# Moving the first weight copy, the second half of the feed-forward rounding and the attention sums' banks in an eight-core transformer block

## The chip, the cores and the metric

The kernel runs on the 8 cores of one Trainium2 chip. The metric is the device time in microseconds of the slowest core. Each core has TensorE (PE), VectorE (DVE), ScalarE (ACT), GpSimd (POOL) and SyncE (SP), which work from instruction streams of their own and meet at semaphores, an SBUF of 128 partitions, and a PSUM of eight banks of 512 fp32 values per partition, called banks 0 to 7 here.

## The reference

Two sequences of 2048 tokens and 256 channels go through two attention layers and a feed-forward layer with weights and activations rounded in blocks of 16 to fp4:

```python
x = L0_attn_hidden
x = x + _layernorm(_L0_attn_ref(_layernorm(x), norm1_w, norm2_w, ...))
x = x + _layernorm(_L0_ffn_ref(_layernorm(x), w_gate, w_up, w_down))

# _L0_attn_ref
x = x + global_latent_attn(rmsnorm(x, norm1_w), g_wq, g_kv_down, g_k_up, g_v_up, g_wo)   # causal, all keys
x = x + local_gqa_attn(rmsnorm(x, norm2_w), l_wq, l_wk, l_wv, l_wo)                      # causal, window of 64
# both: 16 query heads, 4 key heads of 16 channels, rope, q and k scaled to unit length, softmax

# _L0_ffn_ref
gate, y = fp4_linear(x, w_gate), fp4_linear(x, w_up)
return fp4_linear(silu(gate) * y, w_down)      # fp4_linear rounds both operands
```

## The kernel before, in words

Four cores share a sequence of 2048 tokens. Each has two chunks of 256 tokens, one early and one late, so that the causal work is even: four own tiles of 128 tokens and one halo tile with the 64 tokens ahead of each chunk. No core waits for another: each computes the keys and values of all earlier tokens itself, in 14 past tiles (8 fixed, 6 in three slots).

**Opening.** The first layer's norm is folded into the weights. fold(0) (L561) multiplies the latent down projection and w_q (tile w, from g_wq) with a centring matrix; fold(1) makes key and value weights. ScalarE (w1_copy, L925) and VectorE (take_w1, L1107, its instruction L1109) copy the products back, and qkv(i) (L583, matmuls L590) waits for all three copies (w1_done). moments (L1111, instructions L1118 to L1124) are the means and variances of xb's tokens, which root (L941) needs; rotate_tile (L1127), lengths (L1133), rot_step (L1488), root, unit_q (L1137) and unit_k (L1492) rotate and normalise, turn (L593, L599) transposes, and q_copy (L948) and k_copies (L1142) store the result.

**Attention of the first layer** is a list of 52 bursts (GLOBAL, L251, and the window's). scores(n) (L623, matmuls L655) fills four PSUM banks, two pairs of the three pairs 0-1, 2-3 and 4-5; exps(n) (L975, L982) takes the exponentials in two halves into one of three probs buffers; sums(m) (L725, matmuls L723) multiplies these with the values and adds into the accumulator `acc`, bank 6. SUMS puts the sums into chains (L261 to L265), which share `acc` one after the other: four chains of own tiles, six of the slots (flex), three of halos, one of fixed halo tiles, and six late ones. A chain's first sum waits in acc_free until VectorE has added the chain before it to SA, SB or SH (take_own L1184, take_past L1189 with L1212, take_late L1219). take_past needs two instructions of 512 columns a chain.

```python
if SUMS[m] in OPENING:
    after(pe, acc_free, chain_of(SUMS[m]))
```

Bank 7 serves the past tiles' keys (kv, turn_past) first, then the second layer: wo, turn_x1, qkv2, turn2. SHARED (L326) is the order of its users.

**Feed-forward weights.** In eight chunks of 544 columns VectorE takes the block maxima, the scale, its reciprocal, the scaled weight and two mask steps (round_weights, L1269, with L219 to L229), GpSimd subtracts twice and multiplies back (scale_weights, L1530, with L237 and L238), and VectorE transposes (turn_weights, L1285, L1289). They fill the time beside attention. The first gate and up products need six chunks, root1 and the feed-forward rounding all eight. centre_down (L1291) follows the last.

**The second layer and the feed-forward part** go item by item: item_quotients (L1241) divides the sums, wo (L785) projects, join (L1299) adds, then qkv2 (L812), rotate2, lengths2, root2 (L1008), unit_q2, unit_k2, turn2 (L823), window bursts, output (L835), norms, gate_up (L859), gate (L1054, ScalarE), rounding, turn_h and down. gate_up of the first items runs beside the last of attention.

**Order.** PLAN (L69) gives each step of each engine a number, and `planned` (L206) issues an engine's steps in the order of these numbers, once, when the program is written. The numbers are no times at run time: only the order and the semaphores count. keep_busy (L556) issues matmuls of `averages` (L559) whose result nobody reads; BUSY (L334) lists more of them.

## Time and profile before

| | us |
|---|---|
| median of 3 runs | 254.63 (253.56 to 255.32) |
| the profiled execution | 254.36 |
| its span, slowest core (core 0) | 252.8 |
| spans of the eight cores | 249.9 to 252.8 |
| TensorE busy on core 0 | 213.8 (85%) |
| VectorE busy | 176.4 (70%) |
| ScalarE busy | 152.2 (60%) |
| GpSimd busy | 106.4 (42%) |

The span runs from a core's first to its last instruction; the execution's own time has 1.56 us around it. Times in rows count from the start of the core's own span. A matmul of fp32 operands stands in the trace as two records, so the counts there are twice those of the program's order. PE is TensorE's matmuls, PEld its weight loads beside them.

### The profile page before, as it was taken

The numbers are of one execution on the slowest core, as the hardware profiler recorded it, in microseconds if no ns is written. First come the engines' busy times: TensorE is split into PE (matmuls) and PEld (weight loads), VectorE is DVE, ScalarE is ACT, GpSimd is POOL, SyncE is SP. The second block draws the span as 40 slices with busy tenths as digits, with TensorE's granted clock in tenths as the row PEclk, the third lists the DMA queues.
The fourth block names the chain that finished last, engine by engine and source line by source line (L and its number), as shares of the span: only waits on it lengthen the run. The fifth ranks groups of instructions, "written<-read, shape, count | busy, mean of one in ns | idle before, by whom it ended". The sixth has DMA issues, their size and how long they took to land.

```text
span 252.8 us, 6246 instructions; the slowest of 8 cores (249.9 to 252.8 us)
## 1 busy us (share of the span) xinstructions
PE 213.8 (85%) x2030; PEld 122.0 (48%) x2030; DVE 176.4 (70%) x414; ACT 152.2 (60%) x279; POOL 106.4 (42%) x126
## 2 busy tenths in 40 slices
PE   6698789999876878999999899988997846989773
PEld 5456545646332334665543355443464333667552
DVE  3337888775999877789896854555676777458850
ACT  2118446885666776777898657988656626144331
POOL 3058562573899660355486102111321181423710
PEclk9959999999999999999999999999999999799998
DMA  5999203700000000000000000000000000000001
GB/s 121 269 331 307 80 0 117 241 1 3 0 3 0 3 1 4 0 5 0 3 3 3 0 4 3 0 3 1 3 0 1 3 1 0 0 23 0 1 23 41
DMA packets 4783, 10.10 MB, mean 40 GB/s; under 512 B 464, under 2 KB 2448, under 8 KB 4624
## 3 DMA queue, kind: packets, MB, share of 16 engines
q1 hardware_dynamic: 4336, 9.19, 11.8%
q10 hardware_dynamic: 416, 0.52, 0.9%
q8 instruction: 17, 0.28, 0.4%
q14 instruction: 14, 0.11, 0.1%
HBM read 9.18 MB, written 0.52 MB: 38 GB/s over the span
## 4 chain that ended last, share of the span: by engine, by line
PE 51%; issue 13%; DVE 12%; ACT 12%; POOL 6%; DMA 3%; SPq 1%; ACTq 1%; DVEq 1%; POOLq 0%
PE PS L655 16%; PE PS L723 11%; PE PS L904 5%; PE PS L873 5%; ACT probs L982 5%; PE PS L590 3%; DMA xb<-in_xb 3%; PE PS L820 2%; POOL ARENA L237 2%; PE PS L800 2%; PE PS L611 2%; PE PS L846 2%; POOL x L1486 2%; ACT ARENA L1041 1%; DVE SH L1212 1%
## 5 line engine op out<-in xcount | busy, mean ns | idle before, releaser
L982 ACT ACTIVATE probs<-PS 128x1024 f32<-128x1024 f32 (+1 forms) x104 | 97.3, 987 | 32.9 <-PE PS L655 32.4
L723 PE MATMUL PS<-probs,vals 128*32 128x512 f32 (+3 forms) x496 | 55.1, 532 | 6.1 <-DVE SB L1212 3.7
L237 POOL TENSOR_TENSOR ARENA<-ARENA 128x544 f32<-128x544 f32 (+3 forms) x30 | 38.1, 1269 | 48.3 <-DVE ARENA L229 46.0
L873 PE MATMUL PS<-ffT,ARENA 128*128 128x352 f32 x64 | 21.5, 470 | 3.9 <-DVE ARENA L1397 3.3
L655 PE MATMUL PS<-q,kpast 32*128 32x256 f32 (+1 forms) x384 | 23.0, 360 | 1.6 <-ACT probs L982 1.2
L723 PEld LDWEIGHTS PS<-probs,vals 128*32 128x32 f32 (+1 forms) x496 | 11.2, 107 | 24.4 <-issue 22.6
L655 PEld LDWEIGHTS PS<-q,kpast 32*128 32x128 f32 x384 | 16.0, 184 | 12.1 <-issue 11.9
L655 PE MATMUL PS<-qsel,kpast 32*128 32x256 f32 (+1 forms) x288 | 17.3, 360 | 2.8 <-ACT probs L982 2.7
L655 PEld LDWEIGHTS PS<-qsel,kpast 32*128 32x128 f32 x288 | 12.0, 184 | 14.3 <-issue 14.2
L559 PE MATMUL PS<-averages 128*128 128x128 f32 x114 | 16.5, 298 | 1.4 <-POOL eps L1460 1.4
L238 POOL TENSOR_TENSOR ARENA<-ARENA 128x544 f32<-128x544 f32 (+3 forms) x15 | 16.6, 1108 | 2.1
L873 PEld LDWEIGHTS PS<-ffT,ARENA 128*128 128x128 f32 x64 | 11.3, 189 | 12.0 <-issue 7.3
L559 PEld LDWEIGHTS PS<-averages 128*128 128x128 f32 x114 | 15.4, 211 | 2.8 <-issue 2.2
L904 PE MATMUL PS<-ffT,ARENA 128*128 128x256 f32 (+1 forms) x48 | 13.8, 436 | 2.3 <-ACT ARENA L1080 2.3
L225 DVE SCALAR_TENSOR_TENSOR ARENA<-ARENA 128x544 f32<-128x544 f32 (+3 forms) x17 | 13.6, 799 | 0.9
L219 DVE TENSOR_REDUCE ARENA<-ARENA 128x34 f32<-128x544 f32 (+3 forms) x17 | 11.0, 645 | 3.1 <-PE PS L611 2.3
L904 PEld LDWEIGHTS PS<-ffT,ARENA 128*128 128x128 f32 (+1 forms) x48 | 9.5, 213 | 5.6 <-issue 4.3
L1060 ACT ACTIVATE ARENA<-PS 128x176 f32<-128x176 f32 (+1 forms) x12 | 4.4, 363 | 12.7 <-PE PS L873 12.7
L1541 POOL TENSOR_SCALAR small<-small 128x1 f32<-128x1 f32 x5 | 1.0, 204 | 26.0 <-ACT unit L987 25.9
L590 PE MATMUL PS<-w,ARENA 128*128 128x384 f32 x20 | 9.4, 644 | 2.8 <-DVE w L1109 2.8
L1547 POOL TENSOR_TENSOR rot<-rot,rot_s 128x320 f32<-128x320 f32 x5 | 4.3, 862 | 16.6 <-DVE rot_s L522 16.6
L519 DVE TENSOR_TENSOR rot<-qkv_s,rope 128x320 f32<-128x320 f32 x10 | 4.9, 490 | 7.7 <-ACT qkv_s L935 4.1
(153 smaller groups left out, 378.8 us busy)
## 6 DMA issues: line engine op xcount, KB each, us to landing
ARENA<-in_xkT SPq DMA_DIRECT2D x3, 512.0 KB, 11.3
ARENA<-in_xk SPq DMA_DIRECT2D x3, 512.0 KB, 12.0
ARENA<-in_w_gu SPq DMA_DIRECT2D x1, 1408.0 KB, 8.1
ARENA<-in_w_dn SPq DMA_DIRECT2D x1, 768.0 KB, 9.9
xb<-in_xb SPq DMA_DIRECT2D x1, 640.0 KB, 7.4
out<-xb SPq DMA_DIRECT2D x4, 128.0 KB, 1.7
w<-in_l_wqkv SPq DMA_DIRECT2D x1, 384.0 KB, 12.4
w<-in_g_wq ACTq DMA_DIRECT2D x1, 256.0 KB, 3.9
```

Of the source, the lines that this page charges most:

```text
L219: return v.tensor_reduce(s[:, 0, 0:nb], blocks(src), AXIS_X, ALU.max, apply_absolute_value=True)
L225: return v.scalar_tensor_tensor(out=blocks(x), in0=blocks(src), scalar=PRED, in1=s[:, 2, 0:nb].unsqueeze(2).to_broadcast([P, nb, FB]), op0 ...
L237: return eng.tensor_tensor(x, m, x, ALU.subtract)
L238: return eng.tensor_tensor(blocks(dst), blocks(x), s[:, 1, 0:nb].unsqueeze(2).to_broadcast([P, nb, FB]), ALU.mult)
L559: pe.matmul(PS[:, bank, 0:P], averages[:], averages[:], start=True, stop=True)
L590: last = pe.matmul(PS[:, QKV_BANK[i], 0:QKVC], xbT[:, i, k, :], w1[:, k, :], start=(k == 0), stop=(k == DC - 1))
L611: last = pe.matmul(PS[:, PAST_BANK, P * j:P * j + P], xkT[:, k, P * (lo + j):P * (lo + j + 1)], w1[:, k, D:QKVC], start=(k == 0), stop=(k ...
L655: mm = lambda dst, lhs, rhs, start, stop=True: pe.matmul(dst, lhs, rhs, start=start, stop=stop, skip_group_check=True)
L723: return pe.matmul(dst, lhs, rhs, start=start, stop=stop, skip_group_check=True)
L873: last = pe.matmul(PS[:, bank, 0:2 * QUARTER], zT[i % 2][:, k, :], wgu[:, k, 2 * QUARTER * q:2 * QUARTER * (q + 1)], start=(k == 0), stop= ...
L904: last = pe.matmul(PS[:, DOWN_BANK[i], 0:D], fhT[i % 2][0:fw, k, :], wdn[0:fw, k, :], start=(k == 0), stop=(k == len(FC) - 1))
L982: act.activation(probs[:, n % PBUFS, 2 * side:2 * side + 2, 0:w], PS[:, b:b + 2, 0:w], ACT.Exp, scale=SCALE).then_inc(exp_done, 1)
```

## The change

It puts nearly every step at a new number and rewrites three pieces of code.

- Opening: take_w1 stands ahead of the first moments on VectorE, and rotate_tile(0) ahead of the last. On ScalarE the first root stands behind the fourth qkv_copy, exps(0) ahead of root(4). scores(0) stands ahead of turn(1).
- keep_busy: qkv(0) loses its two calls, the second burst's scores its four; scores(0) issues five instead of eight, the first sum four instead of five, and BUSY loses its first entry (eight).
- Banks: chains 5, 7 and 9, every other flex chain, sum in bank 7; all others stay in bank 6. A chain's opening waits for the last chain before it in its own bank (bank_free), those in bank 7 for the past keys' last copies too. wo(0) waits until bank 7's last chain has been taken. take_past waits on acc_free for its own order.
- Weights: chunks 4 to 7 are rounded behind the slots' and halo bursts. In the order before, chunk 4 began among the last flex takes.
- On TensorE the fourth sum now stands behind kv(1), the fifth behind the seventh burst's scores, kv(3) ahead of the seventh sum, and wo(0), qkv2(1), turn2(1), output(0), turn_z(0), turn_z(1) and gate_up(0) change places with neighbours; SHARED follows.

The core of the diff. Of the table two steps are shown, and the new order of SHARED is left out.

```diff
--- before.py
+++ after.py
@@ PLAN @@
-    w1_copy=(11.46, 11.92),
-    take_w1=(11.81,),
+    w1_copy=(8.14, 8.56),
+    take_w1=(8.14,),
...
@@ -266,6 +267,16 @@
 OPENING = [SUMS[0]] + [SUMS[SUMS.index(b) + 1] for b in CHAINS[:-1]]
 
+
+SUM_BANK = [7 if c in range(len(OWN_CHAINS) + 1, len(OWN_CHAINS) + 2 * SLOTS, 2) else 6 for c in range(len(CHAINS))]
+
+
+def bank_free(burst):
+
+    c = chain_of(burst)
+    return max([n + 1 for n in range(c) if SUM_BANK[n] == SUM_BANK[c]], default=0)
+
+
 def chain_of(burst):
 
     m = SUMS.index(burst)
...
-BUSY = [(8, 19), (3, 20), (6, 20), (2, 20), (7, 20), (4, 20)]
+BUSY = [(3, 20), (6, 20), (2, 20), (7, 20), (4, 20)]
 
 def build(nc, t, out):
@@ -435,7 +446,9 @@
         factor = [take([FN]) for _ in range(3)]
 
-        acc = PS[:, 6, :]
+        def acc_of(burst):
+            return PS[:, SUM_BANK[chain_of(burst)], :]
+
         CENTRED = (5, 3)
         QKV_BANK, TURN_BANK, PAST_BANK = (0, 1, 2, 3, 4), (7, 5, 7, 7, 7), 7
         MID_BANK = (7, 7, 7, 7, 4)
@@ -582,7 +595,6 @@
 
             def qkv(i):
                 if i == 0:
-                    keep_busy(2, 4)
                     pe.wait_ge(w1_done, 3)
                 if i in (0, 1, 3):
                     pe.wait_ge(xbT_in[(i + 1) // 2], 16)
@@ -626,7 +638,7 @@
                 if kind == "own":
                     if n == 0:
 
-                        keep_busy(8, 6)
+                        keep_busy(5, 6)
                         pe.wait_ge(masks_in, 16)
                         pe.wait_ge(own1["qkv_out"], 4)
                     tiles = own_tile(a, o) + 1
@@ -636,7 +648,6 @@
                     tiles = own_tile(1, o) + 1
                     if n == 1:
                         pe.wait_ge(own1["qkv_out"], 5)
-                        keep_busy(4, 4)
                     pe.wait_ge(own1["q_out"], tiles)
                     pe.wait_ge(own1["k_out"], 2 * tiles)
                 elif kind in ("flex", "flexh"):
@@ -726,7 +737,7 @@
                 kind, a, o, k = SUMS[m]
                 n = AT["halo", 0, o, 0] if kind == "halo1" else AT[SUMS[m]]
                 if m == 0:
-                    keep_busy(5, 6)
+                    keep_busy(4, 6)
                 pe.wait_ge(exp_done, 2 * (n + 1))
                 pr = probs[:, n % PBUFS, :, :]
                 rows = lambda h: slice(VW * h, VW * (h + 1))
@@ -745,7 +756,10 @@
                     pe.wait_ge(own1["k_out"], 2 * 2)
 
                 if SUMS[m] in OPENING:
-                    after(pe, acc_free, chain_of(SUMS[m]))
+                    after(pe, acc_free, bank_free(SUMS[m]))
+                    if SUM_BANK[chain_of(SUMS[m])] == PAST_BANK:
+                        pe.wait_ge(past["k_out"], 2 * len(GROUPS))
+                acc = acc_of(SUMS[m])
                 opens, ends = SUMS[m] in OPENING, SUMS[m] in CHAINS
                 if kind in ("own", "flex", "fixed"):
                     tile = KT + own_tile(a, k) if kind == "own" else FIXED + OWN * a + k if kind == "flex" else k
@@ -792,6 +806,7 @@
                     pe.wait_ge(mix_own[blk][o], 2)
                 if n == 0:
                     pe.wait_ge(late_in, 64)
+                    pe.wait_ge(acc_free, max(c + 1 for c in range(len(CHAINS)) if SUM_BANK[c] == MID_BANK[0]))
                 if n > TOGETHER:
                     pe.wait_ge(exp_done, 2 * LAST_GLOBAL + 2)
                 elif n != 1:
@@ -1184,6 +1199,7 @@
             def take_own(n):
                 blk, o = n % 2, n // 2
                 v.wait_ge(pv_mm, summed(CHAINS[n]))
+                acc = acc_of(CHAINS[n])
                 v.tensor_copy(SO[blk][:, o, :], acc).then_inc(acc_free, 1)
 
             def take_past(n):
@@ -1191,6 +1207,9 @@
                 kind, s, o, k = PAST_CHAINS[n]
                 count = len(OWN_CHAINS) + n + 1
                 v.wait_ge(pv_mm, summed(PAST_CHAINS[n]))
+
+                v.wait_ge(acc_free, count - 1)
+                acc = acc_of(PAST_CHAINS[n])
                 if kind == "hh":
                     v.tensor_copy(SH[:].rearrange("p b t -> p (b t)"), acc).then_inc(acc_free, 1)
                     kept["SH"] = count
@@ -1220,6 +1239,7 @@
 
                 kind, a, o, k = LATE_CHAINS[n]
                 v.wait_ge(pv_mm, summed(LATE_CHAINS[n]))
+                acc = acc_of(LATE_CHAINS[n])
                 if kind == "fixed":
                     v.wait_ge(acc_free, kept["S", o])
                     v.tensor_tensor(SO[1][:, o, :], acc, SO[1][:, o, :], ALU.add).then_inc(acc_free, 1)
```

**VectorE, opening.** From the last centring step on; `w<-PS` is take_w1's copy, BN_STATS and BN_AGGR are the moments, `rot` is rotate_tile. Before:

```order
L1105 SCALAR_TENSOR_TENSOR x1T<-first,x1T 128x128
L1118 BN_STATS stats<-xb 128x6 x2
L1121 BN_AGGR mv<-stats 128x2 x2
L1118 BN_STATS stats<-xb 128x6 x2
L1121 BN_AGGR mv<-stats 128x2 x2
L1109 COPY w<-PS 128x256
L1118 BN_STATS stats<-xb 128x6
L1121 BN_AGGR mv<-stats 128x2
L1124 TENSOR_SCALAR small<-mv 128x5
L519 TENSOR_TENSOR rot<-qkv_s,rope 128x320
```

After:

```order
L1120 SCALAR_TENSOR_TENSOR x1T<-first,x1T 128x128
L1124 COPY w<-PS 128x256
L1133 BN_STATS stats<-xb 128x6 x2
L1136 BN_AGGR mv<-stats 128x2 x2
L1133 BN_STATS stats<-xb 128x6 x2
L1136 BN_AGGR mv<-stats 128x2 x2
L532 TENSOR_TENSOR rot<-qkv_s,rope 128x320
L535 TENSOR_TENSOR rot_s<-qkv_s,rope 128x160 x2
```

The copy passed two pairs of moments (four tiles), and the first rotation passed the fifth tile's.

**VectorE, from the halo chain's take on.** `SH<-PS` takes the halo chain and adds the slots' halos; rows of ARENA with 544 or 34 columns are a weight chunk's rounding (their line numbers are one higher after the change); `x<-x,PS` is join. Before:

```order
L1195 COPY SH<-PS 128x512
L225 SCALAR_TENSOR_TENSOR ARENA<-ARENA 128x544
L1303 TENSOR_TENSOR x<-x,PS 128x256 x2
L228 TENSOR_SCALAR ARENA<-ARENA 128x544
L1308 TENSOR_SCALAR small<-small 128x1 x2
L229 TENSOR_SCALAR ARENA<-ARENA 128x544
L219 TENSOR_REDUCE ARENA<-ARENA 128x34
L1212 SCALAR_TENSOR_TENSOR SH<-PS,first,SH 128x256 x4
L221 TENSOR_SCALAR ARENA<-ARENA 128x34
L223 RECIPROCAL ARENA<-ARENA 128x34
L225 SCALAR_TENSOR_TENSOR ARENA<-ARENA 128x544
L1212 SCALAR_TENSOR_TENSOR SH<-PS,first,SH 128x256 x2
```

After:

```order
L1214 COPY SH<-PS 128x512
L1323 TENSOR_TENSOR x<-x,PS 128x256 x2
L1328 TENSOR_SCALAR small<-small 128x1 x2
L1231 SCALAR_TENSOR_TENSOR SH<-PS,first,SH 128x256 x6
L1277 STREAM_TRANSPOSE tok<-SH 128x256
L1255 RECIPROCAL inv_tok<-tok 128x8
L1256 TENSOR_TENSOR divided<-tok,inv_tok 128x2x4x16
L1259 STREAM_TRANSPOSE mix<-divided 128x64 x2
L532 TENSOR_TENSOR rot<-qkv_s,rope 128x320
L535 TENSOR_TENSOR rot_s<-qkv_s,rope 128x160 x2
L1338 TENSOR_REDUCE ms_q<-unit 128x20
L1344 TENSOR_SCALAR vals<-qkv_s,small,first 128x4x16
```

The rounding of chunks 4 and 5 no longer stands between the joins and the halo takes; quotients and the second layer's first rotation follow at once.

**TensorE, the last item of the second layer.** `PS<-packed` and `PS<-qsel,kown` are the edge burst's scores, `PS<-probs,vals` sums, `PS<-ffT,ARENA` gate_up (L873 before, L888 after), `PS<-first,ARENA` turn_z, `PS<-wo,mix` wo(4). Before:

```order
L873 MATMUL PS<-ffT,ARENA 128x352 x2
L655 MATMUL PS<-packed 128x256 x4
L655 MATMUL PS<-qsel,kown 64x128 x8
L723 MATMUL PS<-probs,vals 32x512 x4
L800 MATMUL PS<-wo,mix 128x256 x2
L856 MATMUL PS<-first,ARENA 128x128 x2
L723 MATMUL PS<-probs,vals 32x4x64 x4
```

After:

```order
L871 MATMUL PS<-first,ARENA 128x128 x2
L666 MATMUL PS<-packed 128x256 x4
L666 MATMUL PS<-qsel,kown 64x128 x8
L734 MATMUL PS<-probs,vals 32x512 x4
L888 MATMUL PS<-ffT,ARENA 128x352 x2
L815 MATMUL PS<-wo,mix 128x256 x2
L734 MATMUL PS<-probs,vals 32x4x64 x4
```

gate_up(0) moved from ahead of the edge scores to between the sum and wo(4); turn_z(0) came down from ahead of the last local burst's scores, and turn_z(1) left the place behind wo(4).

## Rows read from the trace of the kernel before

**Rows 1.** The cores: span, mean granted TensorE clock.

```profile
core 0: 252.8 us, clock 0.976
...
core 2: 251.0 us, clock 0.977
...
core 4: 250.0 us, clock 0.993
```

**Rows 2.** The page, part 2: granted TensorE clock in 40 slices of 6.32 us.

```profile
PEclk9959999999999999999999999999999999799998
```

**Rows 3.** Timeline, core 0, opening: start, us, engine, line, operation, count, idle before.

```profile
7.17 1.99 PE L574 MATMUL PS<-w,x1T 128*128 128x256 f32 x8
...
10.65 0.75 DVE L1118 BATCH_NORM_STATS2 stats<-xb 128x6 f32<-128x256 f32 x2 [4.72 <-DMA xb<-in_xb]
...
13.21 9.43 PE L590 MATMUL PS<-w,ARENA 128*128 128x384 f32 x20 [2.77 <-DVE w L1109]
```

**Rows 4.** Timeline, core 4, TensorE, opening.

```profile
7.88 3.40 PE L574 MATMUL PS<-w,x1T 128*128 128x256 f32 x8
...
12.91 6.69 PE L590 MATMUL PS<-w,ARENA 128*128 128x384 f32 x20 [0.36 <-DVE w L1109]
...
30.58 1.12 PE L655 MATMUL PS<-q,kown 32*64 32x256 f32 x32
```

**Rows 5.** Timeline, core 0, TensorE, around the second burst's scores.

```profile
31.00 1.06 PE L723 MATMUL PS<-probs,vals 128*32 128x512 f32 x8 [1.44 <-ACT probs L982]
32.00 1.16 PE L559 MATMUL PS<-averages 128*128 128x128 f32 x8
33.08 1.12 PE L655 MATMUL PS<-q,kown 32*64 32x256 f32 x32
```

**Rows 6.** Busy time by stage, core 0: us and count of each engine.

```profile
36.00:64.00 28.00, 27.72 (x306) 15.85 (x303) 20.92 (x50) 19.34 (x34) 14.03 (x20) 1.00 0.26 82
64.00:92.00 28.00, 21.50 (x240) 9.16 (x236) 25.08 (x39) 18.83 (x20) 22.46 (x19) 1.00 0.00 1
92.00:120.00 28.00, 25.30 (x443) 15.07 (x444) 23.58 (x55) 20.60 (x29) 11.10 (x13) 1.00 0.01 2
120.00:140.00 20.00, 19.68 (x198) 9.32 (x194) 16.02 (x37) 17.24 (x26) 13.11 (x14) 1.00 0.01 2
```

**Rows 7.** Waits, core 0, 64 to 101 us: total, times, longest.

```profile
PE PS L723 <- DVE SB L1212: 3.7, 4, 1.1
```

**Rows 8.** Timeline, core 0, ScalarE, the flex bursts' exponentials.

```profile
67.05 1.94 ACT L982 ACTIVATE probs<-PS 128x1024 f32<-128x1024 f32 x2 [1.32 <-PE PS L655]
...
87.71 1.94 ACT L982 ACTIVATE probs<-PS 128x1024 f32<-128x1024 f32 x2 [0.76 <-PE PS L655]
90.40 1.94 ACT L982 ACTIVATE probs<-PS 128x1024 f32<-128x1024 f32 x2 [0.76 <-PE PS L655]
```

**Rows 9.** The page, part 5: groups of instructions, the rounding's multiply.

```profile
L225 DVE SCALAR_TENSOR_TENSOR ARENA<-ARENA 128x544 f32<-128x544 f32 (+3 forms) x17 | 13.6, 799 | 0.9
```

**Rows 10.** Timeline, core 0, GpSimd and VectorE, rounding of two chunks.

```profile
72.48 2.84 POOL L237 TENSOR_TENSOR ARENA<-ARENA 128x544 f32<-128x544 f32 x2
72.52 1.60 DVE L228 TENSOR_SCALAR ARENA<-ARENA 128x544 uint32<-128x544 uint32 x1
...
83.12 0.39 DVE L228 TENSOR_SCALAR ARENA<-ARENA 128x544 uint32<-128x544 uint32 x1
```

**Rows 11.** Timeline, core 0, the last item of the second layer.

```profile
177.82 1.45 PE L873 MATMUL PS<-ffT,ARENA 128*128 128x352 f32 x4
...
188.08 0.48 DVE L1318 TENSOR_REDUCE ms_q<-unit 128x20 f32<-128x320 f32 x1
...
190.06 0.30 ACT L1012 ACTIVATE inv_q<-ms_q,small 128x20 f32<-128x20 f32 x1
...
191.78 0.52 PE L832 MATMUL PS<-first,unit 128*128 128x128 f32 x3 [1.13 <-POOL unit L529]
```

**Rows 12.** Timeline, core 2, TensorE, the same place.

```profile
188.84 0.52 PE L832 MATMUL PS<-first,unit 128*128 128x128 f32 x3 [1.13 <-POOL unit L529]
```

215 lines of the change are left out of this document (108 added, 107 removed).

## The prediction

> **What bounds the kernel now.** I read the span of each core first, because the metric is the slowest core, then the granted clock, then the timeline of the opening on a slow and on a fast core, then TensorE's waits stage by stage, and last the timeline of the end.
>
> Core 0 is the slowest with 252.8 us; core 4 takes 250.0 [rows 1]. The page's clock row has one dip early and one late [rows 2]. The early one explains core 0: its ten query/key/value products wait 2.77 us for VectorE's copy of the centred weights (L1109). That copy stands behind two pairs of moments, which wait for xb until 10.65, though its matmuls ended at 9.16 [rows 3]. TensorE is idle, the granted clock falls from its full level of 2.4 GHz to 1.2 (the 5 of [rows 2]), and the products take 9.43 us. On core 4 g_wq lands later, the matmuls of L574 end at 11.28, the wait is 0.36 us, the clock stays up, and the same products take 6.69 us [rows 4]. Core 4 starts the second burst's scores at 30.58, core 0 at 33.08 [rows 4, 5]. The late start is carried along: core 4 ends 2.8 us before core 0 [rows 1]. So an opening that is shorter shortens the whole. Between 36 and 64 us TensorE is busy 27.72 of 28 us; between 64 and 92 only 21.50 of 28, and there VectorE is busy 25.08 [rows 6]. In that stage a new sum waits for VectorE to empty the one accumulator bank: four waits, 3.7 us up to 101 us [rows 7]. From 120 to 140 TensorE is full again (19.68 of 20). The last 60 us are a chain through all engines.
>
> **The change, part by part.**
>
> (a) Opening. The copy moves ahead of the moments; qkv(0)'s two helper calls and scores(1)'s four go, and the two other waits there lose three and one. On core 0 the products can start one fold pair and one ScalarE copy after 9.16, at about 10.35 instead of 13.21 (-2.9). If the clock stays up they take 6.69 instead of 9.43 (-2.7). The eight helper records ahead of the second scores, 1.16 us [rows 5], stand behind a wait that is over, so they are on the path (-1.1). VectorE can still not begin the moments before 10.65, and ScalarE's first root now stands behind the fourth qkv_copy: I give back 1.2. Core 0 then starts the second scores at 27.6. Core 4 gains less: L574 ends at 11.28 whatever the order, and now its moments, which could begin when xb lands, wait for that as well. Its products start at 12.45 (-0.5), the helpers go (-1.1), the roots' new place gives back 0.6: 29.6. The last core decides, and the last one changes: from 33.08 (core 0) to 29.6 (core 4's kind). Term: -3.5, between -2.0 (the give-back is 2) and -5.5 (all cores do as core 0).
>
> (b) 30 to 64 us. The same work in another order, TensorE full; it can only keep the shift or lose some. One new hold: the seventh burst's exponentials need the buffer that the fourth burst's sum reads (three probs buffers), and this sum now stands behind the seventh scores. A sum of eight records and its hop cost about 1.2 us if nothing covers them, 0 if VectorE and ScalarE are behind anyway. I take +0.6.
>
> (c) Two banks. Chains 5, 7 and 9 sum in bank 7, so an opening waits for the chain before the last, two bursts earlier. The waits on VectorE go, but not what is late next: scores wait for the exponentials. Where only they bind, one burst follows the other after 90.40 - 87.71 = 2.69 us [rows 8]. From 67.05 to 90.40 eight bursts take 23.35 us, 2.92 each. At 2.69 they take 21.5. Term: -1.8, between 0 (VectorE, nearly full, falls two chains behind) and -2.4. The added wait on acc_free in take_past is met by VectorE's own earlier instruction and costs nothing; past_k_out in the opening of a bank-7 chain is long met.
>
> (d) Halo stage. The halo chain opens in bank 6 against chain 8, so the last of the four waits on VectorE goes. From 92 to 120 us TensorE idles 28 - 25.30 = 2.7 us in all [rows 6]; between VectorE's halo takes chunk 4 was rounded, and now rounding begins behind them. The scores' waits for exponentials stay, and wo(0) now waits for bank 7's last take, so only part of the 2.7 can go. Term: -1.0, between 0 and -2.
>
> (e) The four moved chunks. A chunk is seven instructions on VectorE. The dearest takes 0.80 us in the mean [rows 9], a mask step 0.39 us when nothing disturbs it, but 1.60 us beside GpSimd's subtraction [rows 10]. I estimate 0.5 us a step from these, 3.5 us a chunk. About two chunks leave the time before 118 us for 118 to 145. There VectorE has 4.0 us free in 20 [rows 6], and centre_down, two instructions over 1536 columns, moves from ahead of take_late(0) to behind it; at 0.80 us for 544 columns I put it at 4 us. 7 us in, 8 us free: it fits barely, as the free time is not where it is wanted. I take +0.5, between 0 and the 5 us of a rival below. The Trainium skill (SBUF — State Buffer, "Who interferes with whom") says that a VectorE instruction in a two-port mode and a GpSimd instruction exclude each other for their whole length, and the second one fully blocks. By that rule, and the trace agrees (1.60 against 0.39 us), every GpSimd scaling beside a chunk adds to it, which speaks for the rival rather than for 0.5.
>
> (f) The end of attention. gate_up(0), 1.45 us [rows 11], moves from before the last edge scores, where TensorE otherwise waited for exponentials, to between the last sum and wo(4), on the path: +1.3. root2(4) moves ahead of gate(2), whose three activations hold it until 190.06 in the profile; at 188.56 its input was ready [rows 11], so it runs 1.4 earlier; but q2_copy and the key copies now stand behind gate(2), root0(2) and x3(2), which gives 0.9 back: -0.5. Together +0.8, between 0 and +1.3. busy(0)'s helpers go; they end before turn2(4), which waits 1.13 us for GpSimd.
>
> (g) The rest is in its old order, but its length differs by core with the place of the late clock dip: from turn2(4) to the end core 0 takes 252.8 - 191.78 = 61.0 us, core 2 251.0 - 188.84 = 62.2 [rows 1, 11, 12]. Before, the last core into this stage had a short one. With the opening's spread gone, the slowest core is the one with a long stage: +0.9, between 0 and +1.3.
>
> Sum: -3.5 + 0.6 - 1.8 - 1.0 + 0.5 + 0.8 + 0.9 = -3.5. The profiled execution took 254.36 us (span 252.8 and 1.56 around it), the median is 254.63. -3.5 from either gives 250.9 and 251.1; I forecast **251.1 us**, its own range 249.6 to 252.6.
>
> **Rivals.**
>
> Clock. With the helpers cut, TensorE has a longer pause ahead of the first sum: that sum waits for the second key copy, behind exps(0), root(4) and unit_q(4), about 1.9 us of idle time. 1.44 us there left the clock up [rows 5, 2]; 2.77 us in the opening did not [rows 3]. If it falls on the last core, the work behind runs at the lower level as the products did, for +2.7 us at most; some of it waits for ScalarE anyway, so +1.9: 253.0 us. For it: 1.9 lies between. Against: most cores must escape for it not to matter.
>
> The second bank hides a wait that was hidden. If VectorE is the true pace of 64 to 92 us (25.08 of 28 busy), the chain's wait turns into one for VectorE two chains later, and (c) and 0.7 of (d) go: 251.1 + 2.5 = 253.6 us. Against: that it is nearly full is itself partly its waiting behind GpSimd [rows 10].
>
> All cores gain like core 0. It can be, since g_wq's landing varies and an early copy also ends core 0's slump: -5.5 instead of -3.5 in (a): 249.1 us.
>
> Slower: the crowd. The four chunks meet GpSimd's scalings as in the flex stage; two mask steps of each late chunk cost 1.2 more each, 4.8 us for the two that moved, and VectorE reaches take_late(0) some 5 us late instead of 0.5. The window sums all share bank 6 and have no second one, so TensorE stands: 251.1 + 4.5 = 255.6 us. It decides from an excess of 4 us over (e). Against: before, rounding ran beside the same scalings in 120 to 140 us and left TensorE full.
>
> **How the numbers follow.** Forecast 0.50, all cores early 0.13, clock 0.20, bank of no use 0.12, crowd 0.05. About 1% (2.5 us) is what a measurement of this kernel can tell from no change. Below 252.1 us lie four fifths of the forecast (0.40), the early case (0.13), and a third of the clock's and a tenth of the bank's (0.08): faster 0.61. Slower than 257.2 is only the crowd's bad half: 0.03. The same: 0.36. The range reaches to the early case and past the clock's and the bank's: 248.9 to 254.6.
>
> **What would show it.** Products at the higher clock on core 0, starting near 10.4, and ending at 19 on cores of core 4's kind. Second scores near 29.6 on the last core. No TensorE wait for SA or SB from 64 to 101 us and bursts 2.7 us apart. TensorE still full from 120 to 140. A wait of sums for wtok or SB near 140 means the crowd; a granted clock of 0.5 near 27 us means the clock. The forecast is wrong if the second scores start later than 31.5 on any core, or if flex bursts stay at 2.9.

## The result, and the profile after

The changed kernel is slightly slower: median 256.31 us (255.85 to 256.74) against 254.51 us beside it. The ratio is 1.0087, its 95% interval 1.0067 to 1.0107 (the two medians alone give 1.0071). That is inside the 1% that the prediction counted as no change, but the interval lies clear of 1, and a second measurement (e18) gives 1.0090. The profiled execution took 256.74 us. In some executions a part of a chip's cores ran at a lower clock (slow runs): ratios leave these out, none is given where they were nearly all (the first four experiments and e14), and stages are read on the cores that did not.

The cores after, beside [rows 1]: they take 252.0 (core 2) to 255.2 us, where five of eight had taken under 252 before, and core 7 is slowest.

```profile
core 2: 252.0 us, clock 0.979
...
core 7: 255.2 us, clock 0.957
```

The page's clock row, beside [rows 2], now of core 7. A fall is a stretch in which the granted clock is at half, 1.2 GHz. This core has two in the opening (near 10 and 26 us) and three late (near 194, 209 and 221 us).

```profile
PEclk9799799999999999999999999999997968799998
```

To see where the time went I took one mark for each burst: the start of its first exponential on ScalarE (L982 before, L997 after), in us of the core's span. Core 0 was the slowest before and core 7 is after; e8 and the rows below it are experiments that come below.

| kernel, core | burst 0 | 1 | 20 | 30 | 34 | 49 | 50 | first down | span |
|---|---|---|---|---|---|---|---|---|---|
| before, 0 | 28.61 | 34.37 | 95.87 | 126.92 | 137.68 | 180.54 | 195.49 | 216.58 | 252.8 |
| before, 4 | 26.11 | 31.86 | 93.45 | 124.51 | 135.28 | 178.35 | 193.11 | 214.44 | 250.0 |
| after, 0 | 25.47 | 33.09 | 92.86 | 123.49 | 136.10 | 178.79 | 195.07 | 216.66 | 252.9 |
| after, 4 | 26.43 | 33.60 | 93.48 | 124.12 | 136.71 | 179.40 | 195.68 | 217.43 | 253.0 |
| after, 7 | 26.75 | 32.74 | 92.52 | 123.25 | 135.75 | 178.44 | 196.30 | 218.89 | 255.2 |
| e8 banks and copy, 4 | 26.37 | 32.13 | 92.24 | 123.15 | 133.95 | 176.69 | 191.49 | 212.95 | 249.0 |
| e12 and the tail, 1 | 26.03 | 31.79 | 92.05 | 122.96 | 133.76 | 176.08 | 192.36 | 214.14 | 249.6 |
| e17 and stretch and tail, 4 | 26.26 | 32.02 | 92.22 | 123.01 | 135.46 | 178.15 | 194.43 | 217.62 | 253.3 |
| e5 helpers back, 4 | 26.61 | 32.58 | 92.19 | 122.84 | 135.42 | 178.09 | 194.37 | 215.99 | 252.0 |
| e18 changed again, 4 | 26.45 | 33.90 | 93.78 | 124.51 | 137.02 | 179.72 | 196.00 | 217.91 | 254.0 |

On core 0 the change is 3.1 us ahead at burst 0. It loses 1.9 of it to burst 1, wins 1.7 to burst 20, loses 1.8 from 30 to 34 and 1.3 from 49 to 50, and ends level. Core 4, which had no early slump, begins 0.3 us late and ends 3 us late. Core 7, which sets the time now, takes 2.9 us more than core 0 before from 49 to 50 and 1.5 more from there to the first down. Three places lose time.

**Ahead of burst 1.** Core 4, TensorE, beside [rows 4, 5]:

```profile
12.39 6.69 PE L602 MATMUL PS<-w,ARENA 128*128 128x384 f32 x20 [0.71 <-ACT w L943]
...
26.20 1.06 PE L572 MATMUL PS<-averages 128*128 128x128 f32 x8
30.12 1.38 PE L734 MATMUL PS<-probs,vals 128*32 128x512 f32 x8 [2.86 <-DVE kown L1160]
31.42 2.01 PE L666 MATMUL PS<-q,kown 32*64 32x256 f32 x32
```

The same core's VectorE, which makes the key copies of tiles 1 and 2:

```profile
29.03 0.42 DVE L538 TENSOR_TENSOR unit<-rot,inv_q 128x256 f32<-128x256 f32 x1 [0.57 <-ACT inv_q L961]
29.37 1.12 DVE L1160 TENSOR_SCALAR kown<-PS,first 128x128 f32<-128x128 f32 x4
```

Busy time of core 4 in stretches of 2 us, PE, PEld, DVE, ACT, POOL; the granted clock is the third number from the end:

```profile
28.00:30.00 2.00, 0.00 (x0) 0.00 (x0) 1.41 (x7) 1.30 (x5) 1.02 (x3) 1.00 0.00 0
30.00:32.00 2.00, 1.88 (x24) 0.61 (x32) 1.87 (x9) 0.00 (x0) 0.25 (x2) 0.69 0.02 4
32.00:34.00 2.00, 2.00 (x35) 0.95 (x19) 1.85 (x10) 0.40 (x1) 1.62 (x4) 0.50 0.00 0
```

These lines are one chain: the first sum waits 2.86 us for key copies, these stand on VectorE behind the unit queries of tile 4, and these behind exps(0) and root(4) on ScalarE. TensorE does nothing from 28 to 30 us, then the clock is at 1.2 GHz, and the second scores take 2.01 us where they took 1.12 in [rows 4]. All eight cores show a fall between 22 and 36 us; before none did. On six it comes like this, at 29 to 31 us. On cores 5 and 7 it comes at 22.8 and 24.9 us, near the first scores, and ends before the second: these two take 6.0 us from burst 0 to 1, the six 6.8 to 7.6. So the slowest core is not one that pays most here.

**120 to 140 us.** Busy time of core 0, beside [rows 6]:

```profile
36.00:64.00 28.00, 27.23 (x292) 15.25 (x289) 23.22 (x53) 19.84 (x33) 14.43 (x19) 1.00 0.26 82
64.00:92.00 28.00, 23.11 (x263) 9.82 (x268) 23.91 (x39) 19.86 (x21) 24.37 (x19) 1.00 0.01 1
92.00:120.00 28.00, 26.12 (x442) 15.79 (x446) 16.95 (x44) 21.93 (x34) 4.56 (x8) 1.00 0.01 2
120.00:140.00 20.00, 17.60 (x179) 7.64 (x171) 16.13 (x36) 15.23 (x22) 11.09 (x11) 1.00 0.01 2
```

TensorE gains 1.6 us of busy time in the flex stage and 0.8 in the next, and loses 2.1 in the last. VectorE is only 0.1 us busier there than before: not its load but the place of its work matters. Core 0's timelines of four engines:

```profile
130.43 2.83 POOL L238 TENSOR_TENSOR ARENA<-ARENA 128x544 f32<-128x544 f32 x2 [1.61 <-DVE ARENA L230]
...
132.21 1.40 DVE L532 TENSOR_TENSOR rot<-qkv_s,rope 128x320 f32<-128x320 f32 x1 [0.40 <-ACT qkv_s L1014]
...
133.54 1.48 DVE L535 TENSOR_TENSOR rot_s<-qkv_s,rope 128x160 f32<-128x160 f32 x2
...
133.72 1.11 POOL L239 TENSOR_TENSOR ARENA<-ARENA 128x544 f32<-128x544 f32 x1 [0.45 <-POOL ARENA L238]
...
135.56 0.31 ACT L1027 ACTIVATE inv_q<-ms_q,small 128x20 f32<-128x20 f32 x1 [0.82 <-DVE ms_q L1338]
...
137.37 1.15 PE L666 MATMUL PS<-q,kpast 32*128 32x256 f32 x16 [1.16 <-ACT probs L997]
```

Two rotations of item 2 run while GpSimd scales a moved chunk and take 1.40 and 1.48 us. So ms_q is late, ScalarE waits 0.82 us in root2(2), burst 34's exponentials stand behind that, and the scores behind these wait 1.16 us. That is one of two losses here: the step from burst 33 to 34 takes 3.30 us (2.59 before), and already the one from 32 to 33 takes 3.57 (2.75 before). e16 comes back to both.

**The end of attention.** Core 0, TensorE, beside [rows 11]: turn_z(1), gate_up(2), turn2(4).

```profile
187.06 0.41 PE L871 MATMUL PS<-first,ARENA 128*128 128x128 f32 x2
188.08 1.42 PE L888 MATMUL PS<-ffT,ARENA 128*128 128x352 f32 x4 [0.61 <-ACT ARENA L1067]
190.06 0.52 PE L847 MATMUL PS<-first,unit 128*128 128x128 f32 x3 [0.56 <-POOL unit L542]
```

The same core's ScalarE: root1(2) behind x3(2), the last of gate(3), burst 50's exponentials.

```profile
192.74 0.51 ACT L1056 ACTIVATE ARENA<-xb,neg_mean 128x256 f32<-128x256 f32 x1 [1.20 <-DVE xb L1383]
...
194.76 0.35 ACT L1079 ACTIVATE ARENA<-ARENA 128x176 f32<-128x176 f32 x1
195.07 1.94 ACT L997 ACTIVATE probs<-PS 128x1024 f32<-128x1024 f32 x2
```

turn2(4) stands 11.3 us behind burst 49's exponentials (190.06 against 178.79), where it stood 11.2 behind them in [rows 11], but burst 50's exponentials stand 1.3 us further behind them. They do not wait for turn2(4) but for the feed-forward chain ahead of them on ScalarE: hid(2), x3(2), root1(2), gate(3). That chain begins at gate_up(2), which now has turn_z(1) and its copy right ahead of it. It starts 9.3 us behind burst 49's exponentials instead of 6.9. In the kernel before, core 0, these started at 180.54 and gate_up(2) here:

```profile
187.44 1.42 PE L873 MATMUL PS<-ffT,ARENA 128*128 128x352 f32 x4
```

Of these 2.4 us, 1.4 stand at gate_up(1) already, behind gate_up(0)'s new place.

On core 7, the slowest, a fall of the clock comes on top, just behind turn2(4), where the eight helpers of busy(0) stood. It takes 17.86 us from burst 49 to 50 instead of core 0's 16.28:

```profile
190.00:192.00 2.00, 0.75 (x5) 0.44 (x3) 1.23 (x4) 1.02 (x5) 0.00 (x0) 1.00 0.02 4
192.00:194.00 2.00, 2.00 (x10) 0.79 (x10) 0.92 (x4) 1.38 (x5) 0.00 (x0) 0.53 0.00 0
```

### The profile page after: what moved, and what is told of

Its sections match the earlier page's. It is cut to its first block, busy times and chain, and to the rows that moved or that the text cites. A ratio compares the mean times of both kernels' runs of the same rounds, so it can differ in the third digit from the quotient of the medians.

```text
span 255.2 us, 6186 instructions; the slowest of 8 cores (252.0 to 255.2 us)
## 1 busy us (share of the span) xinstructions
PE 213.9 (84%) x1994; PEld 119.8 (47%) x1994; DVE 177.3 (69%) x414; ACT 153.2 (60%) x279; POOL 106.0 (42%) x126
## 4 chain that ended last, share of the span: by engine, by line
PE 57%; ACT 19%; issue 11%; DVE 9%; DMA 1%; POOL 1%; ACTq 1%; DVEq 0%; POOLq 0%
PE PS L666 19%; ACT probs L997 11%; PE PS L734 10%; PE PS L888 7%; PE PS L919 5%; PE PS L623 3%; PE PS L835 2%; PE PS L602 2%; PE PS L815 2%; PE PS L861 2%; PE PS L587 1%; DMA first<-in_first 1%; ACT ARENA L1056 1%; DVE SH L1231 1%; DVE rot_s L535 1%
## 5 line engine op out<-in xcount | busy, mean ns | idle before, releaser
L997 ACT ACTIVATE probs<-PS 128x1024 f32<-128x1024 f32 (+1 forms) x104 | 97.5, 990 | 34.1 <-PE PS L666 31.8
L238 POOL TENSOR_TENSOR ARENA<-ARENA 128x544 f32<-128x544 f32 (+3 forms) x30 | 38.5, 1284 | 62.3 <-DVE ARENA L230 60.2
L888 PE MATMUL PS<-ffT,ARENA 128*128 128x352 f32 x64 | 23.8, 510 | 4.6 <-DVE ARENA L1417 3.7
L888 PEld LDWEIGHTS PS<-ffT,ARENA 128*128 128x128 f32 x64 | 12.4, 206 | 13.5 <-issue 9.4
L666 PE MATMUL PS<-packed 64*128 64x256 bf16 (+1 forms) x84 | 7.5, 289 | 6.8 <-ACT probs L997 4.9
L572 PE MATMUL PS<-averages 128*128 128x128 f32 x78 | 11.7, 304 | 1.4 <-POOL eps L1480 1.4
L572 PEld LDWEIGHTS PS<-averages 128*128 128x128 f32 x78 | 11.1, 222 | 1.6 <-issue 1.4
L666 PE MATMUL PS<-q,kown 32*128 32x256 f32 (+2 forms) x192 | 10.6, 395 | 0.0
L666 PEld LDWEIGHTS PS<-packed 64*128 64x128 bf16 x84 | 3.5, 97 | 14.7 <-issue 14.4
```

The costliest lines, as they stand in the source:

```text
L238: return eng.tensor_tensor(x, m, x, ALU.subtract)
L572: pe.matmul(PS[:, bank, 0:P], averages[:], averages[:], start=True, stop=True)
L666: mm = lambda dst, lhs, rhs, start, stop=True: pe.matmul(dst, lhs, rhs, start=start, stop=stop, skip_group_check=True)
L888: last = pe.matmul(PS[:, bank, 0:2 * QUARTER], zT[i % 2][:, k, :], wgu[:, k, 2 * QUARTER * q:2 * QUARTER * (q + 1)], start=(k == 0), stop= ...
L997: act.activation(probs[:, n % PBUFS, 2 * side:2 * side + 2, 0:w], PS[:, b:b + 2, 0:w], ACT.Exp, scale=SCALE).then_inc(exp_done, 1)
```

## The experiments

Names like e8 are labels of kernels. A helper call is one matmul and two records of the trace. Most edits move steps of the plan; then the diff names them in the form `engine: step`.

**e1, e2: the opening.** e1 fills the pause with helpers, e2 takes the opening of before, helpers included.

```diff
 # e1, in the changed kernel, ahead of the first sum
-                    keep_busy(4, 6)
+                    keep_busy(14, 6)
```

> The kernel after, with 14 helper calls ahead of the first sum instead of 4 (10 more, 2.4 us, inside the 2.9 us that it waits there for the second key copy). If the clock in the opening is what costs (theory 1), the granted clock stays at its upper level between 24 and 36 us on all cores, the first sum and the second scores take 1.06 and 1.12 us instead of 1.38 and 2.01, the second exponentials come 1.3 us earlier than after, and the time is 1.0 to 1.5 us under the changed kernel's (ratio to the kernel before near 1.004). If the new order of the opening is what costs (theory 2), the clock stays up but the second exponentials come within 0.5 us of where they were, and the time is the changed kernel's within 0.4 us.

> The kernel after, with the opening of before: the order of the steps up to the second chain's opening sum on TensorE, to the first exponentials on ScalarE, to the last key copy on VectorE and the last unit_k on GpSimd, and all helper calls there. Everything behind is the changed kernel's. Theory 1 and 2 both put part of the loss in the opening: the cores whose g_wq lands late start the second exponentials 1.7 us earlier than in the changed kernel, the others 1.3 us later, and the slowest core hardly moves: ratio to before 1.002 to 1.008. Theory 3, that all of the loss comes behind the opening (halo stage and end of attention), expects 1.007 to 1.010 here as well; were the opening all of it, the ratio would be 0.99.

e1: the early fall is gone, and bursts 0 to 1 take 5.97 us on core 0 (after 7.62). But its cores 0 and 1 now show a fall just behind turn2(4), which in the changed kernel cores 5 and 7 have, and take 17.8 and 17.9 us from burst 49 to 50 (core 0 after 16.28):

```profile
188.00:192.00 4.00, 3.04 (x16) 1.31 (x16) 2.58 (x8) 2.34 (x10) 0.00 (x0) 0.70 0.00 2
```

e2: 0 to 1 takes 5.76 us as before and burst 20 is at 91.18 on core 2, yet burst 50 is at 193.38, 16.27 us behind burst 49. So the opening was not the whole of it: the end of attention loses its 1.3 us whatever the opening.

**e3, e4: the two gains, each alone, in the kernel before.** e3 adds SUM_BANK and its waits, with wo(0) behind the sum of burst 22; e4 moves one step.

```diff
 # e4
-VectorE: moments(0), moments(1), take_w1
+VectorE: take_w1, moments(0), moments(1)
```

> The kernel before, with chains 5, 7 and 9 in bank 7 and wo(0) moved behind the halo chain's sum (its bank must be free); no other step moves. By the traces, in which the stage from the second to the 21st exponentials fell from 61.5 to 59.8 us, this alone is worth 1.7 us and lasts to the end: ratio 0.993. If the gain is lost again in the halo stage for a reason that lies in the banks (the halo chains wait for takes that VectorE has not reached), the ratio is 0.998 to 1.000 and the stage from the 21st to the 28th exponentials grows from 21.2 to over 22 us.

> The kernel before, with VectorE's copy of the first weights ahead of the moments and nothing else. If the copy is what held the products on the slow cores, the products start near 10.4 us on cores whose g_wq is there by 9.2, the early dip of the clock goes, their second exponentials come 3 to 5 us earlier, and the slowest core is one whose g_wq lands late: 1 to 2.5 us under before (ratio 0.990 to 0.996). If moments held back by a late g_wq are the price, the late cores lose 0.5 to 1 us against before and the ratio is 0.996 to 1.000.

TensorE's waits from 64 to 101 us in e3, core 2, beside [rows 7]: none for SB is left, and those for exponentials take over, as (c) had it.

```profile
PE PS L662 <- ACT probs L993: 5.6, 10, 0.6
```

Bursts 1 to 20 take 60.2 us (61.5 before). In e4 core 0 starts the products at 10.40 us, at the higher clock (10.35 and 6.69 us were forecast), and its whole span is 248.2 us. The other three cores that can be read take 249.2, 250.8 and 251.1; the last two have a fall near 76 us and take 1.4 us more from burst 1 to 20 than core 3:

```profile
10.40 6.69 PE L586 MATMUL PS<-w,ARENA 128*128 128x384 f32 x20
```

**e8: both gains together, in the kernel before, nothing else.**

> The kernel before with two parts of the change only: the sums' second bank (with wo(0) behind the sum of burst 22), and take_w1 ahead of the moments. All helpers and every other order are of the kernel before. Theory (both gains are real and add; what makes the changed kernel slower is in the rest of the new order): banks -1.3, copy -1.2, together -2.5 us, ratio 0.990, 20 exponentials behind burst 0's in about 65.9 us instead of 67.3, no fall of the clock between 24 and 36 us. Rival (the two gains are the same time, since TensorE is full from 36 to 64 us and the spread of the cores is set elsewhere): -1.2 us, ratio 0.995.

252.28 us, ratio 0.9913 (0.9895 to 0.9931), the size that was expected if they add. It beats the kernel before by 0.9% and, by the two ratios, the changed one by 1.7%. Its slowest core takes 250.7 us. What is lost is in the rest of the change, its order and its helpers.

**e5: helpers in both places of the changed kernel.**

```diff
-                    keep_busy(4, 6)
+                    keep_busy(14, 6)
...
             def turn2(n):
+                if n == 4:
+                    pe.wait_ge(acc_free, 19)
+                    keep_busy(8, 6)
```

> The changed kernel with fourteen helper calls instead of four ahead of the first sum (as in the earlier run) and, new, eight ahead of turn2(4), where the kernel before had its eight. Theory (the pause ahead of the last turn lets the granted clock fall near 190 us as soon as no early fall has happened): the clock stays at full level from 176 to 200 us on every core, the time from burst 49's exponentials to burst 50's goes from 17.8 back to about 16.3 us, and the whole takes about 254.5 us, ratio to the kernel before 1.000. Rival 1 (the clock falls there whatever TensorE does, because of what was done long before): still 17.8 us and a fall near 190 us on most cores, ratio 1.007. Rival 2 (the helpers themselves stand on the path): clock up, but 17 us and more, ratio 1.004.

Core 4, the opening. The first sum starts as late as in the changed kernel (30.30), but the second scores take 1.12 us instead of 2.01:

```profile
26.36 3.29 PE L568 MATMUL PS<-averages 128*128 128x128 f32 x28
30.30 1.07 PE L730 MATMUL PS<-probs,vals 128*32 128x512 f32 x8 [0.65 <-DVE kown L1159]
31.30 1.12 PE L662 MATMUL PS<-q,kown 32*64 32x256 f32 x32
```

No core falls from 20 to 200 us. Ratio 1.0053 (1.0005 to 1.0101), 16.28 us from burst 49 to 50. The clock held, and the kernel is still no faster than before (its interval nearly reaches 1) and slower than e8. Against e8, core 4 is level at burst 20, 1.5 us late at burst 34 and 2.9 at burst 50. So the falls in the opening and near 190 us are the smaller part of the loss.

**e13: the changed opening on e8**, helpers cut as in the change, orders up to 92 us.

> The kernel with banks and copy, with the changed kernel's order and helpers from the start to burst 20 (about 92 us). Theory (with the short helpers the granted clock falls between 24 and 36 us on every core, and the first sum waits 2.8 us for the second key copies): burst 1's exponentials 1.5 us later, burst 20's 1.0 to 1.2 later, whole +1.1 us, ratio 0.996. Rival (the order from 36 to 64 us gives that back): burst 20's exponentials within 0.3 us, ratio 0.991.

0.9940 (0.9923 to 0.9956). All eight cores show the fall. Cores 1 and 7, where it comes at 22.8 and 24.7 us, take 6.0 us from burst 0 to 1, the others 6.7 to 7.6. Against e8's ratio that is 0.3% of the whole, less than I expected, and the two intervals overlap: from burst 1 to 20 the new order gives 0.3 us back.

**e14, e12: the tail.** e14 moves one step on each of two engines of e8.

```diff
-TensorE: wo(4), turn_z(1), sum 51, turn_x1(4), gate_up(1), qkv2(4), output(2), gate_up(2)
+TensorE: wo(4), sum 51, turn_x1(4), gate_up(1), qkv2(4), output(2), turn_z(1), gate_up(2)
-ScalarE: zT_copy(1), square_sum(4), x1T_copy(3), gate(1), qkv2_copy(4), square2(4), gate(2)
+ScalarE: square_sum(4), x1T_copy(3), gate(1), qkv2_copy(4), square2(4), zT_copy(1), gate(2)
```

> One step of the new tail alone: the kernel with banks and copy, where only turn_z(1) stands behind output(2) on TensorE and zT_copy(1) behind square2(4) on ScalarE, as in the changed kernel. Theory (this step is what makes burst 50's exponentials late, through gate_up(2) and the chain behind it): burst 49's exponentials to burst 50's 15.9 us instead of 14.8, ratio 0.996. Rival (the loss is in root2(4) ahead of gate(2), which leaves q2_copy and the key copies behind gate(2), root0(2) and x3(2)): 14.8 to 15.1 us here, ratio 0.992.

Core 6, TensorE: the same picture as in the changed kernel, turn_z(1), then gate_up(2) behind its copy.

```profile
183.11 0.41 PE L867 MATMUL PS<-first,ARENA 128*128 128x128 f32 x2 [0.17 <-DVE ARENA L1412]
184.12 1.42 PE L884 MATMUL PS<-ffT,ARENA 128*128 128x352 f32 x4 [0.61 <-ACT ARENA L1063]
```

Burst 50's exponentials start at 192.17, 15.8 us behind burst 49; e8's core 6 took 14.8. This one step costs 1.0 us by itself; the whole tail costs 1.3 to 1.5. That does not leave 0.3 to 0.5 for gate_up(0): the two delays both stand ahead of gate_up(2), and a part of their sum is absorbed behind it. No run moved gate_up(0) alone.

e12 takes the changed order from about 160 us on, cut at sum 44 on TensorE, without helpers ahead of turn2(4).

> The same for the changed kernel's order from 160 us on, now with TensorE cut at sum 44 as ScalarE is, and without helpers ahead of turn2(4). Theory (turn_z(1) and zT_copy(1) behind output(2) and square2(4) make gate_up(2), hid(2), x3(2), root1(2) and gate(3) late, and burst 50's exponentials stand behind these on ScalarE): burst 49's exponentials to burst 50's 16.2 us instead of 14.8, whole +1.4 us, ratio 0.997; with a fall of the clock near 190 us 17.8. Rival: 14.8 us, ratio 0.992.

0.9947 (0.9907 to 0.9987), 16.28 us as expected on core 1. But burst 49 comes 0.4 to 0.7 us earlier behind burst 34 than in e8, so from burst 0 to 50 core 1 takes 166.3 us and e8's core 4 165.1, and the ratio's interval overlaps e8's. In the stage the tail's price is clear; in the whole time it is not. Core 0 shows a fall just behind turn2(4) and takes 17.8 us from burst 49 to 50. Over all runs that end this way, without the helpers (the changed kernel, e1, e2, e12, e17, e18), it is 12 of 48 cores (2, 5, 0, 1, 1, 3); with them ahead of turn2(4) (before, e3, e4, e5, e8, e13, e14) none of 56. e9, below, ends without them too and has none, behind a stall and a fall at 161 to 172 us.

**e9, e10, e11, e15: pieces that don't fit.** e9 is e12 with TensorE cut at sum 48; e10, e11 and e15 put the changed order from 92 us on into e8, with TensorE's cut at sums 48, 44 and 45.

> The kernel with two banks and the early copy, and with the order of the changed kernel from about 160 us on: gate_up(0) ahead of wo(4), root2(4) ahead of gate(2), q2_copy and the last key copies behind gate(2), root0(2) and x3(2), no helpers ahead of turn2(4). Theory (the new tail order costs time by itself): burst 49's exponentials to burst 50's take 16.3 us instead of 14.95, and 17.8 on cores whose clock falls near 190 us; the whole is 1.5 to 2.5 us slower than the kernel with banks and copy alone, ratio 0.997 to 1.000. Rival (the tail's order is worth nothing, and the loss comes only from starting it late and in the wrong clock phase): under 0.5 us slower, ratio 0.991.

> The kernel with two banks and the early copy, and with the order of the changed kernel from about 92 to 160 us: the last four chunks of feed-forward weights rounded behind the slots' and halo bursts, centre_down behind take_late(0), qkv2(1) and turn2(1) earlier. Theory (this order costs about 1.1 us between bursts 20 and 27 and nothing behind them): bursts 20 to 27 22.3 us instead of 21.1, bursts 27 to 49 63.6, ratio 0.994. Rival (VectorE's crowd in 118 to 145 us): 27 to 49 takes over 65 us, ratio 1.0. Rival 2 (the order is worth nothing by itself): 21.1 and 63.5, ratio 0.990.

> The earlier run with the changed kernel's order from 92 to 160 us cut TensorE's order too far on (at sum 48 instead of sum 44), so that TensorE reached turn2(3) in another order than ScalarE. Here the cut is the same on all engines. Theory (VectorE's crowd: rot and rot_s of qkv2(2) stand behind a chunk's steps and beside GpSimd's scalings, so burst 33's exponentials wait for root2(2) on ScalarE): burst 49's exponentials come 1.4 us later than in the kernel with banks and copy alone, all of it between the exponentials of bursts 30 and 34; whole +1.4 us, ratio to before 0.997. Rival (the order itself is worth nothing, the loss belongs to the seam): under 0.4 us, ratio 0.992.

> The kernel with banks and copy, with the changed kernel's order from 92 us until both orders have done the same steps on every engine (sum 45 on TensorE, root1(0) on ScalarE, k2_copies(3) on VectorE). Theory (rot and rot_s of qkv2(2) behind a chunk's steps and beside GpSimd's scalings delay burst 33's exponentials): burst 34's exponentials 1.4 us later than in the kernel with banks and copy alone, and still 1.4 us at burst 49's; ratio to before 0.997. Rival (the order is worth nothing by itself, and the loss seen at burst 49 came from the opening): under 0.4 us, ratio 0.992.

Ratios 1.0229, 1.0442, 1.0164 and 1.0312: all far off, and none measures what it was made for. In e9 TensorE stands 2.84 us ahead of turn2(3), since ScalarE makes root2(3) one burst later than TensorE turns. In e15, cut so that every engine had done the same steps, scores wait for exponentials, these stand on ScalarE behind root0(1), and its input comes late from VectorE, where it stands behind a step of z(0) that waits for ScalarE itself:

```profile
176.53 1.61 PE L663 MATMUL PS<-q,kpast 32*128 32x256 f32 x16 [3.90 <-ACT probs L994]
```

So I took the stretch together with its own tail.

**e17, e18: stretch and tail together; the changed kernel again.**

> Banks and copy, the changed kernel's order from 92 us to the end, the kernel before's opening, order up to 92 us, and helpers there. Theory (the parts add): 1.4 + 0.9 us above banks and copy, ratio 1.000, with burst 49's exponentials to burst 50's at 16.3 us. Rival (they overlap, since a late start hides the tail's wait): ratio 0.997. Rival 2 (together they are worse, through the phase of the clock): 1.004.

> The changed kernel itself, on the same chip as the runs beside it. Theory: ratio 1.009 again, of which 0.3 to 0.4% is the opening (fall of the clock between 24 and 36 us on every core), the rest as in the run with stretch and tail. Rival (chips differ, and the changed kernel is no slower here): 1.003.

1.0077 (1.0050 to 1.0103) and 1.0090 (1.0056 to 1.0123). Almost the whole loss is in the order behind 92 us, with the helpers ahead of turn2(4) cut; what e18 has beyond e17 (opening, order and helpers up to 92 us) is 0.13%, which these intervals do not tell from nothing. Core 4 of e17 is 1.5 us behind e8's at burst 34 and 49, 2.9 at burst 50. From there to the first down it takes 23.2 us, e8's core 4 21.5: a late fall of the clock meets it from 204 to 212 us. e8's core 0, which a fall of that length meets as well, takes 22.8.

**e16: the scaling out of the rotations' way.** As e15, with the scaling of chunk 5 and the turn that follows it moved back.

```diff
-GpSimd:  mid_factor(2), scale_weights(5), rot2(2), unit_k2(2), scale_weights(6)
+GpSimd:  mid_factor(2), rot2(2), unit_k2(2), scale_weights(5), scale_weights(6)
-VectorE: turn_weights(5), unit_q2(2), round_weights(40), round_weights(41), k2_copies(2)
+VectorE: unit_q2(2), round_weights(40), round_weights(41), k2_copies(2), turn_weights(5)
```

> The kernel of the stretch alone, with one thing moved: GpSimd scales chunk 5 behind rot2(2) and unit_k2(2) instead of ahead of them (and VectorE turns this chunk behind k2_copies(2)). Theory (VectorE's rot and rot_s take 1.40 and 1.47 us only because GpSimd's scaling runs beside them): they take about 0.48 and 0.56 us, burst 34's exponentials come 1.0 us earlier than in the stretch alone, ratio 0.994. Rival (they are late because qkv2(2) comes one burst later, and the scaling only fills the wait): under 0.3 us earlier, 0.997.

Core 1: VectorE's two rotations, then the scores that waited 1.16 us and now wait 0.45, and a sum some 10 us later:

```profile
131.27 0.49 DVE L527 TENSOR_TENSOR rot<-qkv_s,rope 128x320 f32<-128x320 f32 x1 [0.63 <-ACT qkv_s L1011]
131.67 0.58 DVE L530 TENSOR_TENSOR rot_s<-qkv_s,rope 128x160 f32<-128x160 f32 x2
...
135.72 1.15 PE L663 MATMUL PS<-q,kpast 32*128 32x256 f32 x16 [0.45 <-ACT probs L994]
...
145.32 1.06 PE L731 MATMUL PS<-probs,vals 128*32 128x512 f32 x8 [2.63 <-DVE SB L1241]
```

The rotations take 0.49 and 0.58 us instead of e15's 1.40 and 1.47 once GpSimd is quiet. The Trainium skill (SBUF — State Buffer, "Who interferes with whom") has it that a VectorE instruction with two inputs in SBUF, as these have, contends with a GpSimd instruction that reads SBUF. By these rows the trace agrees. The step from burst 33 to 34 is back at 2.59 us (3.30 in e15). But burst 34's exponentials come only 0.5 us earlier against burst 20's, half of what I expected and a third of the 1.5 us by which e15 is behind e8 there. The step from 32 to 33 still takes 3.57 us (2.79 in e8): its exponentials stand on ScalarE behind qkv2(2)'s copy and square, and that copy waits for TensorE, which makes qkv2(2) one burst later than e8 does:

```profile
130.69 0.48 ACT L1011 COPY qkv_s<-PS 128x384 f32<-128x384 f32 x1 [0.46 <-PE PS L832]
...
131.85 1.94 ACT L994 ACTIVATE probs<-PS 128x1024 f32<-128x1024 f32 x2
```

No run put qkv2(2) back alone, so this second half is read from the trace and not shown by an edit. And the chunk that is now late meets take_late(0): the sum behind waits 2.63 us, and the kernel is slower still, 1.0459 (1.0420 to 1.0499). The moved rounding fits between neither.

## Why the prediction was wrong

Forecast 251.1 us, range 248.9 to 254.6; measured 256.3. By its own terms:

(a) −3.5, the opening: this term failed. On the last core burst 1's exponentials start at 34.35 us (core 3), against 34.37 (core 0) before: nothing of the 3.5 arrives. The last second scores start at 32.17, past the 31.5 that the prediction had named as the sign of being wrong. What it said of core 0's products held: they run at the higher clock, from 11.42 in the changed kernel and 10.40 in e4. On core 4 the steps can be told apart. The products start 0.5 us earlier and the new order costs 0.6 ahead of the first scores, both as forecast. The step that failed is the next: the first sum stands 6.25 us behind the first scores, 4.73 before, as it now waits 2.86 us for key copies. These 1.5 us are in no term. I had seen the wait, used it only as the cause of a slump in the clock rival, and left it out of the sum. The clock rival then came true as well, on all cores. Its price from burst 0 to 1, e5 against the changed kernel, is 1.2 us on core 4, 1.6 on core 0 and nothing on cores 5 and 7. e5's first sum starts no earlier than the changed kernel's, so the wait is one cost and the clock another. The four helper calls ahead of the second scores were on the path, as forecast: in e5 these start 1.00 us behind the sum, 2.08 in [rows 5]. The helpers ahead of the first sum are another matter: they fill a wait.

(b) +0.6: not seen. Bursts 1 to 20 take 59.8 us in the changed kernel (60.8 and 61.1 on cores 2 and 6, where the fall lasts to 36 us) and 60.1 in e8, with before's order.

(c) −1.8: right in mechanism and size: bursts 1 to 20 1.7 us shorter in the changed kernel, 1.3 with banks alone, and the flex bursts one behind the other in 2.7 us.

(d) −1.0: too much; bursts 20 to 30 gain 0.4 us on both cores.

(e) +0.5: this step failed too, and it weighs more than (a) in the end: +1.8 us from burst 30 to 34, and 1.5 of it still stand at burst 49 (e17 against e8). I asked whether 7 us of work fit 8 us of free time, and looked for the price at take_late(0). It was paid ahead of it: 0.7 at item 2's rotations, which feed ScalarE, which feeds the scores (e16 takes it back), and 0.8 one burst earlier, at qkv2(2)'s new place, which the prediction did not read. The crowd rival had the right pair of engines for the first half and the wrong victim, and its point of decision (4 us of excess) was far too high, because an order that is served in turn needs no excess to stall. "TensorE still full from 120 to 140" was what would have shown it right; it is busy 17.60 of 20 us.

(f) +0.8: right in place, +1.3 on core 0, the upper end, and +2.9 on the slowest core. gate_up(0) does put 1.4 us on the path, as forecast. root2(4) moves up in the order but not in time: on core 0 it stands 9.5 us behind burst 49's exponentials in both kernels. And neither is what burst 50's exponentials wait for; they stand behind the feed-forward chain that turn_z(1)'s new place, which I did not read, holds back by 1.0 us alone (e14). busy(0)'s helpers were not free to leave out: they went for nothing in my sum, and where the clock falls without them, it is 1.6 us more, on some cores, the slowest of both profiled executions of the changed kernel among them (core 7 here, core 3 in e18).

(g) +0.9: the late stage's spread is real. From burst 50 to the first down the cores of before take 21.1 to 22.6 us with the place and length of the late falls, those of the changed kernel 21.6 to 22.6; the slowest core had 21.1 before and has 22.6 now, +1.5.

Put together for the slowest core (core 0 before, core 7 after), the profiled executions give: burst 1 1.6 us earlier, 1.7 gained to burst 20 and 0.3 to burst 30, then 1.7 lost to burst 34, 0.2 gained to 49, 2.9 lost to 50 and 1.5 behind it: 2.3 us, close to the 2.4 by which the spans differ. The forecast had −3.5.

The gains were forecast about right and are measurable alone (0.9913). What was not forecast are two chains that pass through three engines each.

What stays open: why the late fall of the clock lasts some 3 us on some cores and 7 on others, and what makes one core of four fall near 190 us without helpers and the others not. The fall near the first scores is as open: the pause ahead of them is 1.9 us in e5 too, where no core falls, and e5's added helpers come only behind it. e17 against e12 differs by 1.3%, some 3.3 us, of which 1.5 (against e8) to 2.1 (against e12) stand at burst 49; the rest lies in the stages in which that fall lands, and was not separated from it. The stretch from 92 to 160 us alone on e8 could not be measured.

## What to carry to other kernels

A change that bundles a resource (a bank), one early step and a newly planned order is worth taking apart: here two small edits gave 0.9%, and the new order around them, with its cut helpers, took 1.7% back. When work is moved into free time of an engine, don't compare sums of free time; read the next short steps behind it on that engine, and who waits for them two engines on. Before cutting filler matmuls, look at what the pause behind them waits for: filler in a wait is free, and a pause can cost the clock.
